# Spreading the last norm rows by TensorE, moving a statistics merge, and 18 scan slots instead of 16

## Chip, cores and metric

The kernel runs on one core of a Trainium2 chip. The metric is the device time of one execution in microseconds (us), median of the runs shown; less is better. All times below are us unless marked otherwise.

## What is computed

The input is x of shape (4, 128, 128, 128), channels second; the 65,536 positions are tokens of 128 channels. First a transformer-like block, token by token, then a recurrent layer over the tokens:

```python
x = x + block(x) + block_transposed(x)     # token-wise, so both give the same: x + 2 t
#   t = ln0(x_norm);  t = t + silu(ln1(t)) @ W_out.T
#   w = ln2(t) @ W_whiten.T;  t = t + sigmoid(w @ W_recep.T) * (relu(w @ W_key.T) ** 2 @ W_value.T)
Wx = ln(tokens) @ W.T                      # the norm before the recurrent layer
Wx = batchnorm over all 65,536 tokens of Wx, with gamma and beta
y  = scan over time: y = sigmoid(Wx_t + y @ V.T)
out = tokens + y
```

The reference scans over 16,384 time steps for each of 4 images. The kernel cuts each image's time into 256 chunks of L = 64 steps that run side by side, and first runs WARM = 12 steps of the chunk before so that each chunk starts with the right state; a comparison at the end tells whether that was enough, and otherwise a serial path runs (it does not in these executions).

## The kernel before, in words

**Names.** A tile is N = 512 tokens, NT = 128 tiles. A scan step needs 1024 columns (NC = 4 images x 256 chunks), two tiles. Two tensors pass through HBM between the stages: `x_prime` (xp, the block's result) and `w_x` (wx, the input of the batch norm).

**Phase 1** is a software pipeline that each engine runs with `phase1`: step m handles tile m - k at stage k (n0 to n10). Steps 0 to 14 and 127 to 137 are written out, those between are a loop of four steps. `live` says whether a stage has a tile in this step; `ring` counts the DMAs of a buffer pair. Each engine does the stages in its own written order and they meet by semaphores only. In the order of one tile's life:
- ScalarE normalizes (L720, L727), TensorE turns and multiplies by W_out (L361, L373), VectorE adds: t1 (L552), turned by TensorE into channel layout.
- The norm of t1 and of xp is applied late: its factor 1/std is one number per token, so in channel layout a row of 512 numbers, the same for all partitions. GpSimd computes two such rows of different tiles together: `rs_b` (L834, pow -0.5) takes tile n's ln2 factor and tile n-4's norm ahead of the recurrent layer (PAIR_B = 4). VectorE transposes it (L527), SP stores four quarters in HBM (`rs_rows`, L273) and loads the row back, the same for all partitions (`rs_bc`, L279). A "row set" k is that of tile k and tile k-4; there are 132.
- VectorE multiplies t1 by its row: y2 (L533). ScalarE and VectorE split y2 into two halves (L711, L556). TensorE multiplies these by the gate weights (`rec`, three products, L366 to L368) and by the four hidden blocks (`hidden(0..3)`, the same lines). ScalarE applies relu (`relu[j]`, L743, L746, L706, L715) and then the square (`hid[j]`, L703, L700, L733, L736) in another buffer. `value(0..3)` (L382) multiplies the four by W_value. VectorE forms rkv (L613) and GpSimd xp = rkv + xt (L819).
- TensorE turns xp (L361) for its statistics on VectorE (`sums("e")`, L484 with ste; `mean_var`, L490), and multiplies it by the folded weights wf_T (L428). VectorE multiplies that by the row from rs_bc: wx (L539), and takes bn_stats of it (L542), which go into `bn_parts`.
- SP stores xp (L276) and wx (L269).

TensorE's order in one step: turn t1, value(0), value(1), rec, turn xp, hidden(0), turn u, hidden(1), value(2), value(3), hidden(2), wf_T product, hidden(3), W_out product. Stages of different tiles stand side by side in it: value(0..3) of tile k-1 and hidden(0..3) of tile k.

**Batch-norm merge.** bn_aggr over the parts of tiles 0 to 119 (`early_moments`, L496) runs on VectorE between its steps 131 and 132; a second one (L625) merges its result with the remaining parts. From it come scale and bias.

**Scan.** Every step has, for each of four groups, a product with V_T (TensorE, L452), an add of the scaled wx (VectorE, L638) and a sigmoid (ScalarE, L766); the state replaces wx in its slot. GpSimd adds it to xp in two halves (L849), SP stores the sum (L326). A slot holds wx and xp of one step (8 KB per partition). Of 16 slots (SLOTS), 7 (AHEAD) lie in memory of their own, `ahead`, and SP loads them during steps 96 to 109 of phase 1; the other 9 lie in `arena`, over phase 1's buffers, and are loaded when the last bn_stats is done. The wx of the last 12 steps has buffers of its own (`tail`). After the store of step s SP loads wx of step s + SLOTS into the same slot (up to step 51), then waits until the store of step s - 2 has landed and loads xp of step s - 2 + SLOTS.

## Time and profile before

| | us |
|---|---|
| runs shown | 1565.27, 1565.84, 1565.9 |
| median | 1565.84 |
| profiled execution | 1565.95 |
| its span (first to last instruction) | 1564.1 |
| around the span | 1.85 |
| busy: TensorE, VectorE, ScalarE, GpSimd | 1439.8, 1353.7, 1333.2, 1133.2 |

The profile is of one execution. PE is TensorE's matmuls, PEld its weight loads, DVE VectorE, ACT ScalarE, POOL GpSimd, SP the queue that issues DMAs. In views with engine columns, the numbers behind the stretch are its length, the busy time of PE, PEld, DVE, ACT and POOL (instructions in brackets), the granted clock of TensorE as a share of 2.4 GHz, the mean share of the 16 DMA engines, and GB/s. Fp32 products are recorded as two matmuls.

### The profile page before, as it was taken

To read this page: it belongs to the slowest core of one execution; us is meant where nothing else is said; L and a number is where in the kernel's file an instruction comes from. 1 tells how busy PE (TensorE), PEld (TensorE's weight loads), DVE (VectorE), ACT (ScalarE), POOL (GpSimd) and SP (SyncE) were. 2 spreads that over 40 slices of the span, in tenths; PEclk is the share of its full clock that TensorE was granted. 3 is DMA by queue.
4 is the path that set the end of the run, shared out by engine and by line. 5 is a ranking of instruction groups with operands and counts; after the bars stand their busy time and mean duration, and the time that the engine had idled before them with its cause. 6 is when DMAs were issued, how large, how long until landed. Compare 5 with 4: busy or idle time off the path is not lost.

```text
span 1564.1 us, 33390 instructions
## 1 busy us (share of the span) xinstructions
PE 1439.8 (92%) x6381; PEld 986.6 (63%) x6381; DVE 1353.7 (87%) x5711; ACT 1333.2 (85%) x2740; POOL 1133.2 (72%) x1052
## 2 busy tenths in 40 slices
PE   4999999999999999999999999999999998696571
PEld 2666666666666666666666666666666664474340
DVE  4799999999999999999999999999999986695464
ACT  3899999999999999999999999999999985595461
POOL 5777777777777777777777777777777763099676
PEclk9999999999999999999999999999999999899996
DMA  2344544554555455555555456666455544999999
GB/s 96 123 148 160 161 156 158 157 156 159 161 161 161 161 160 154 156 159 156 157 158 157 155 161 202 215 202 215 161 160 183 178 153 144 347 371 417 419 404 378
DMA packets 129741, 306.54 MB, mean 196 GB/s; under 512 B 22048, under 2 KB 22176, under 8 KB 129696
## 3 DMA queue, kind: packets, MB, share of 16 engines
q1 hardware_dynamic: 128976, 305.22, 58.4%
q10 hardware_dynamic: 720, 0.86, 0.2%
q14 instruction: 33, 0.27, 0.1%
q8 instruction: 12, 0.20, 0.0%
HBM read 204.80 MB, written 101.20 MB: 196 GB/s over the span
## 4 chain that ended last, share of the span: by engine, by line
PE 85%; DMA 5%; POOL 2%; issue 2%; ACT 2%; DVE 1%; SPq 0%; POOLq 0%; DVEq 0%; ACTq 0%
PE bank L382 28%; PE bank L361 11%; PE bank L366 9%; PE bank L368 9%; PE bank L367 9%; PE bank L373 7%; PE bank L428 7%; PE bank L452 5%; DMA out<-arena 2%; DMA ahead<-w_x 1%; POOL arena L849 1%; ACT tail L766 1%; DMA arena<-w_x 1%; DMA out<-ahead 1%; POOL rs_a L812 0%
## 5 line engine op out<-in xcount | busy, mean ns | idle before, releaser
L382 PE MATMUL bank<-arena,value_T 128*128 128x512 f32 x1024 | 481.6, 593 | 0.0
L823 POOL TENSOR_TENSOR arena<-arena,ln_rows 128x512 f32<-128x512 f32 x128 | 164.7, 1287 | 241.4 <-ACT arena L720 241.4
L484 DVE BATCH_NORM_STATS2 st<-arena 128x6 f32<-128x128 f32 x1536 | 317.2, 273 | 8.4 <-POOL arena L826 8.4
L366 PE MATMUL bank<-y_hi,key_lo 128*128 128x512 f32 x512 | 324.3, 633 | 0.0
L382 PEld LDWEIGHTS bank<-arena,value_T 128*128 128x128 f32 x1024 | 184.3, 190 | 133.6 <-issue 122.7
L361 PE MATMUL bank<-ident,arena 128*128 128x128 f32 x1536 | 233.6, 275 | 15.0 <-ACT arena L727 12.7
L720 ACT ACTIVATE arena<-arena,shift,rs_a 128x128 f32<-128x128 f32 x512 | 209.9, 482 | 21.2 <-DVE shift L546 19.0
L834 POOL TENSOR_TENSOR rs_b<-veps_b,neg_half 128x8 f32<-128x8 f32 x132 | 217.5, 1647 | 10.4 <-POOL veps_b L831 0.2
L812 POOL TENSOR_TENSOR rs_a<-veps_a,neg_half 128x8 f32<-128x8 f32 x129 | 211.4, 1639 | 14.4 <-POOL veps_a L808 6.6
L361 PEld LDWEIGHTS bank<-ident,arena 128*128 128x128 f32 x1536 | 187.9, 142 | 53.3 <-ACT arena L727 17.2
L727 ACT ACTIVATE arena<-arena,shift,rs_a 128x128 f32<-128x128 f32 x512 | 210.2, 484 | 4.1 <-DVE shift L560 4.1
L368 PE MATMUL bank<-y_hi,key_hi 128*128 128x512 f32 x512 | 202.7, 396 | 0.0
L367 PE MATMUL bank<-y_lo,key_hi 128*128 128x512 f32 x512 | 201.9, 394 | 0.0
L826 POOL TENSOR_TENSOR arena<-arena,ln_rows 128x512 f32<-128x512 f32 x128 | 165.4, 1292 | 10.0
L819 POOL TENSOR_TENSOR arena<-arena 128x512 f32<-128x512 f32 x128 | 163.9, 1280 | 7.7 <-PE bank L428 7.7
L484 DVE BATCH_NORM_STATS2 ste<-bank 128x6 f32<-128x128 f32 x512 | 114.1, 285 | 42.3 <-PE bank L361 38.9
L711 ACT ACTIVATE y_hi<-arena 128x512 fp32r<-128x512 f32 x128 | 80.8, 631 | 76.2 <-issue 53.0
L373 PEld LDWEIGHTS bank<-small_T,arena 128*128 128x128 f32 x1024 | 136.1, 194 | 14.9 <-ACT arena L750 4.2
L373 PE MATMUL bank<-small_T,arena 128*128 128x128 f32 x1024 | 138.0, 279 | 2.6 <-ACT arena L750 2.6
L367 PEld LDWEIGHTS bank<-y_lo,key_hi 128*128 128x128 f32 x512 | 98.5, 192 | 60.9 <-issue 60.3
L428 PE MATMUL bank<-arena,wf_T 128*128 128x512 f32 x256 | 131.6, 596 | 5.2 <-DVE arena L539 5.2
L366 PEld LDWEIGHTS bank<-y_hi,key_lo 128*128 128x128 f32 x512 | 97.9, 191 | 61.0 <-issue 60.4
(116 smaller groups left out, 2932.9 us busy)
## 6 DMA issues: line engine op xcount, KB each, us to landing
arena<-rs_rows SPq DMA_DIRECT2D x132, 512.0 KB, 4.9
arena<-in_x_t SPq DMA_DIRECT2D x128, 256.0 KB, 4.7
arena<-in_x_c SPq DMA_DIRECT2D x128, 256.0 KB, 5.2
x_prime<-arena SPq DMA_DIRECT2D x128, 256.0 KB, 2.0
w_x<-arena SPq DMA_DIRECT2D x128, 256.0 KB, 5.0
arena<-x_prime SPq DMA_DIRECT2D x36, 512.0 KB, 10.0
out<-arena SPq DMA_DIRECT2D x36, 512.0 KB, 9.1
ahead<-x_prime SPq DMA_DIRECT2D x28, 512.0 KB, 8.9
```

The lines of the kernel that those rows point to most:

```text
L361: mm = pe.transpose(bank[:, j * C:(j + 1) * C], tile[:, j * C:(j + 1) * C], ident[:, :])
L366: pe.matmul(bank, lo, m_hi, start=True, stop=False)
L367: pe.matmul(bank, hi, m_lo, start=False, stop=False)
L368: return pe.matmul(bank, hi, m_hi, start=False, stop=True)
L373: mm = pe.matmul(bank[:, j * C:(j + 1) * C], tile[:, j * C:(j + 1) * C], weights, start=True, stop=True)
L382: return pe.matmul(p_kv[:, :], value_T[:, j * C:(j + 1) * C], hid[j], start=(j == 0), stop=(j == HB - 1))
L428: pe.matmul(p_wx[:, :], wf_T[:, :], xp[n6 % 2], start=True, stop=True).then_inc(wx_mm, 1)
L484: s_ = dve.bn_stats(st[k][:, 6 * j:6 * j + 6], tile[:, j * C:(j + 1) * C])
L720: s_ = act.activation(xn[:, j * C:(j + 1) * C], x_tok[n0 % 2][:, j * C:(j + 1) * C], ACT.Identity, bias=shift0[:, j:j + 1], scale=rs_a[n0 ...
L727: s_ = act.activation(u[:, j * C:(j + 1) * C], t0[n1 % 2][:, j * C:(j + 1) * C], ACT.Identity, bias=shift1[:, j:j + 1], scale=rs_a[(n1 + P ...
L812: pool.tensor_tensor(rs_a[n0 % 2][:, :], veps_a[:, :], neg_half[:, :], ALU.pow).then_inc(rs_a_ok, 1)
L834: pool.tensor_tensor(rs_b[:, 0:2 * BLK], veps_b[:, :], neg_half[:, :], ALU.pow).then_inc(rs_b_ok, 1)
```

## The change

- SLOTS is 18 and AHEAD 10. So 10 pairs are loaded in phase 1, in steps 96 to 115, and 8 lie in the arena. The room comes from the arena, which loses the four `relu` buffers: relu writes `hid[j]` and the square works in place. The relus wait for the value products that read the same buffer for the tile before (kva_mm, kv_mm). The reserve for DMA descriptors in SBUF is set to 1024 bytes.
- `early_moments` covers tiles 0 to 121 and runs inside VectorE's step 132, behind the mean and variance of tile 125 and ahead of rkv of tile 126.
- Row sets 130 and 131 (factors of tiles 126 and 127) don't go through HBM. GpSimd computes only their four columns. VectorE multiplies the identity by each column (four tensor_scalar of 128 columns), which gives a diagonal; TensorE multiplies a matrix of ones by the four diagonals side by side, so that each partition holds the row. ScalarE copies the two wf_T products from PSUM to SBUF, the last of which goes to a bank of its own and doesn't wait for the wx of the tile before. VectorE multiplies copy by row, and takes bn_stats.

```diff
     PAIR_A, PAIR_B = 1, 4
-    AHEAD = 7
-    SLOTS = 16
+    AHEAD = 10
+    SLOTS = 18
     LN_EPS = 1e-5
-    BN_EARLY, BN_LAG = 120, 11
+    LATE = 2
+    BN_EARLY = 122
...
         xt = tile(4)
-        relu = tile(HB)
         hid = tile(HB)
         recep = tile(2)
         (rkv,) = tile()
         xp = tile(2)
         wx = tile(2)
         assert arena_at[0] * N <= (SLOTS - AHEAD) * 2 * NC
-        key_raw, key_wT, key_g = relu[3], relu[1], relu[2]
-        whiten, rec_wT, rec_g = hid[3][:, 0:C], hid[0][:, 0:C], hid[1][:, 0:C]
+        key_raw, key_wT, key_g = hid[3], hid[1], hid[2]
+        whiten, rec_wT, rec_g = xt[3][:, 0:C], hid[0][:, 0:C], xt[2][:, 0:C]
...
@@ -183,6 +183,10 @@
         def first(base, n):
             return isinstance(base, int) and base + n == 0
+
+        def is_tile(base, n, k):
+
+            return isinstance(base, int) and base + n == k
         def later(base, n):
@@ -209,6 +213,12 @@
         def variances(both):
             return both[:, :].rearrange("p (j t) -> p j t", t=2)[:, :, 1]
+
+        late_wx, late_diag, late_row, late_mm = [xn, xg], [u, gate], [p_u, p_t1], [p_wx, p_hb]
+
+        def late_rs(k):
+
+            return rs_b[:, (2 + k) * BLK:(3 + k) * BLK]
...
                 if live(base, n10):
                     wait(sp, wx_ok, base + n10 + 1)
                     sp.dma_start(half_step(wx_d, base, n10), wx[n10 % 2]).then_inc(wx_stored[n10 % 2], 16)
-                if live(base, n4, PAIR_B):
+                if live(base, n4, PAIR_B - LATE):
...
                 if live(base, n8):
                     wait(sp, xp_ok, base + n8 + 1)
                     sp.dma_start(half_step(xp_d, base, n8), xp[n8 % 2]).then_inc(xp_stored[n8 % 2], 16)
-                if live(base, n4, PAIR_B):
+                if live(base, n4, PAIR_B - LATE):
...
                     hidden(2, p_ha).then_inc(hid_mm[2], 1)
                 if live(base, n6):
                     wait(pe, xp_ok, base + n6 + 1)
-                    wait(pe, wx_ok, base + n6)
-                    pe.matmul(p_wx[:, :], wf_T[:, :], xp[n6 % 2], start=True, stop=True).then_inc(wx_mm, 1)
+                    if is_tile(base, n6, NT - 1):
+                        pe.wait_ge(relu_ok[3], NT)
+                        pe.matmul(late_mm[1][:, :], wf_T[:, :], xp[(NT - 1) % 2], start=True, stop=True).then_inc(wx_mm, 1)
+                    else:
+                        wait(pe, wx_ok, base + n6)
+                        pe.matmul(p_wx[:, :], wf_T[:, :], xp[n6 % 2], start=True, stop=True).then_inc(wx_mm, 1)
...
+            pe.wait_ge(t1_ok, NT)
+            pe.wait_ge(y2_ok, NT)
+            pe.wait_ge(xt_ok, NT)
+            for k in range(LATE):
+                pe.wait_ge(late_diag_ok, k + 1)
+                pe.matmul(late_row[k][:, :], ones[:, :], late_diag[k], start=True, stop=True).then_inc(late_row_mm, 1)
...
                 n0, n1, n2, n3, n4, n5, n6, n7, _, n9, n10 = (m - k for k in range(11))
-                if live(base, n4, PAIR_B):
+                if live(base, n4, PAIR_B - LATE):
...
-                if live(base, n9):
+                if live(base, n9, -LATE):
...
-                if live(base, n10):
+                if live(base, n10, -LATE):
...
                     mean_var("e")
+                if is_tile(base, n7, NT - 3):
+                    early_moments()
...
-            dve.wait_ge(pool_prep, 13)
...
+            dve.wait_ge(pool_prep, 14)
...
-            phase1(dve, step, (BN_EARLY + BN_LAG, early_moments))
+            phase1(dve, step)
+
+            for k in range(LATE):
+                dve.wait_ge(rs_b_ok, NT + PAIR_B - LATE + k + 1)
+                for j in range(BLK):
+                    d = dve.tensor_scalar(late_diag[k][:, j * C:(j + 1) * C], ident[:, :], late_rs(k)[:, j:j + 1], None, ALU.mult)
+                d.then_inc(late_diag_ok, 1)
+            for k in range(LATE):
+                n = NT - LATE + k
+                dve.wait_ge(late_wx_ok, k + 1)
+                dve.wait_ge(late_row_mm, k + 1)
+                dve.wait_ge(wx_stored[n % 2], ring(0, n - 2, 2))
+                dve.tensor_tensor(wx[n % 2], late_wx[k], late_row[k][:, :], ALU.mult).then_inc(wx_ok, 1)
+                dve.wait_ge(wx_ok, n + 1)
+                dve.bn_stats(bn_parts[:, n * 6:n * 6 + 6], wx[n % 2]).then_inc(bn_ok, 1)
...
@@ -696,14 +733,12 @@
                 n0, n1, _, _, n4, n5 = (m - k for k in range(6))
                 if live(base, n5):
                     wait(act, relu_ok[1], base + n5 + 1)
-                    wait(act, kva_mm, base + n5)
-                    act.activation(hid[1], relu[1], ACT.Square).then_inc(hid_ok[1], 1)
+                    act.activation(hid[1], hid[1], ACT.Square).then_inc(hid_ok[1], 1)
                     wait(act, relu_ok[0], base + n5 + 1)
-                    wait(act, kva_mm, base + n5)
-                    act.activation(hid[0], relu[0], ACT.Square).then_inc(hid_ok[0], 1)
+                    act.activation(hid[0], hid[0], ACT.Square).then_inc(hid_ok[0], 1)
                     wait(act, hid_mm[2], base + n5 + 1)
-                    wait(act, hid_ok[2], base + n5)
-                    act.activation(relu[2], p_ha[:, :], ACT.Relu, bias=hid_bias[:, 2:3]).then_inc(relu_ok[2], 1)
+                    wait(act, kv_mm, base + n5)
+                    act.activation(hid[2], p_ha[:, :], ACT.Relu, bias=hid_bias[:, 2:3]).then_inc(relu_ok[2], 1)
...
                 if live(base, n5):
                     wait(act, hid_mm[3], base + n5 + 1)
-                    wait(act, hid_ok[3], base + n5)
-                    act.activation(relu[3], p_hb[:, :], ACT.Relu, bias=hid_bias[:, 3:4]).then_inc(relu_ok[3], 1)
+                    wait(act, kv_mm, base + n5)
+                    act.activation(hid[3], p_hb[:, :], ACT.Relu, bias=hid_bias[:, 3:4]).then_inc(relu_ok[3], 1)
...
                 if live(base, n5):
                     wait(act, relu_ok[2], base + n5 + 1)
-                    wait(act, kv_mm, base + n5)
-                    act.activation(hid[2], relu[2], ACT.Square).then_inc(hid_ok[2], 1)
+                    act.activation(hid[2], hid[2], ACT.Square).then_inc(hid_ok[2], 1)
                     wait(act, relu_ok[3], base + n5 + 1)
-                    wait(act, kv_mm, base + n5)
-                    act.activation(hid[3], relu[3], ACT.Square).then_inc(hid_ok[3], 1)
+                    act.activation(hid[3], hid[3], ACT.Square).then_inc(hid_ok[3], 1)
                 if live(base, n4):
                     wait(act, rec_mm, base + n4 + 1)
                     wait(act, rkv_ok, base + n4 - 1)
                     act.activation(recep[n4 % 2], p_ha[:, :], ACT.Tanh, bias=tanh_half[:, :], scale=0.5).then_inc(recep_ok, 1)
                     wait(act, hid_mm[0], base + n4 + 1)
-                    wait(act, hid_ok[0], base + n4)
-                    act.activation(relu[0], p_hb[:, :], ACT.Relu, bias=hid_bias[:, 0:1]).then_inc(relu_ok[0], 1)
+                    wait(act, kva_mm, base + n4)
+                    act.activation(hid[0], p_hb[:, :], ACT.Relu, bias=hid_bias[:, 0:1]).then_inc(relu_ok[0], 1)
                     wait(act, hid_mm[1], base + n4 + 1)
-                    wait(act, hid_ok[1], base + n4)
-                    act.activation(relu[1], p_hc[:, :], ACT.Relu, bias=hid_bias[:, 1:2]).then_inc(relu_ok[1], 1)
+                    wait(act, kva_mm, base + n4)
+                    act.activation(hid[1], p_hc[:, :], ACT.Relu, bias=hid_bias[:, 1:2]).then_inc(relu_ok[1], 1)
...
             phase1(act, step)
+            for k in range(LATE):
+                act.wait_ge(wx_mm, NT - LATE + k + 1)
+                act.activation(late_wx[k], late_mm[k][:, :], ACT.Copy).then_inc(late_wx_ok, 1)
             act.activation(table_first[:, :], neg_half[:, 0:1], ACT.Sigmoid)
...
+            pool.memset(ones[:, :], 1.0).then_inc(pool_prep, 1)
...
                     wait(pool, var_b, base + n2 + 1)
-                    wait(pool, turned, base + n2)
-                    pool.tensor_tensor(rs_b[:, 0:2 * BLK], veps_b[:, :], neg_half[:, :], ALU.pow).then_inc(rs_b_ok, 1)
-
-            pool.wait_ge(pool_prep, 13)
+                    if isinstance(base, int) and base + n2 >= NT + PAIR_B - LATE:
+                        k = base + n2 - NT - PAIR_B + LATE
+                        wait(pool, turned, NT + PAIR_B - LATE)
+                        pool.tensor_tensor(late_rs(k), veps_b[:, BLK:2 * BLK], neg_half[:, 0:BLK], ALU.pow).then_inc(rs_b_ok, 1)
+                    else:
+                        wait(pool, turned, base + n2)
+                        pool.tensor_tensor(rs_b[:, 0:2 * BLK], veps_b[:, :], neg_half[:, :], ALU.pow).then_inc(rs_b_ok, 1)
+
+            pool.wait_ge(pool_prep, 14)
...
-    nc = bacc.Bacc("TRN2", target_bir_lowering=False, num_devices=1)
+    nc = bacc.Bacc("TRN2", target_bir_lowering=False, num_devices=1, dynamic_dma_scratch_size=1024)
```

## Rows read from the trace of the kernel before

**Rows 1.** The page, 40 slices: busy tenths of TensorE, share of the DMA engines.

```profile
PE   4999999999999999999999999999999998696571
...
DMA  2344544554555455555555456666455544999999
```

**Rows 2.** Busy time of each engine by stretch, without loads ahead, then with them.

```profile
845.00:945.00 100.00, 100.00 (x453) 68.43 (x452) 94.26 (x424) 94.00 (x191) 75.58 (x71) 1.00 0.50 159
945.00:1045.00 100.00, 100.00 (x454) 68.48 (x452) 94.34 (x425) 94.09 (x192) 75.57 (x72) 1.00 0.68 209
```

**Rows 3.** The chain of waits, 1300 to 1310: start us, us, what.

```profile
1300.47 0.23 PE bank L366
...
1304.75 0.69 DVE arena L613
1305.44 3.31 DVE bn_mv L496
...
1309.08 0.70 DVE arena L533
```

**Rows 4.** TensorE's instructions in order of time, 1306 to 1334; idle before in brackets.

```profile
1306.80 1.88 PE L382 MATMUL bank<-arena,value_T 128*128 128x512 f32 x4
1311.66 0.47 PE L366 MATMUL bank<-y_hi,rec_lo 128*128 128x512 f32 x1 [2.97 <-issue]
...
1327.46 1.02 PE L428 MATMUL bank<-arena,wf_T 128*128 128x512 f32 x2
1333.69 2.05 PE L428 MATMUL bank<-arena,wf_T 128*128 128x512 f32 x2 [5.21 <-DVE arena L539]
```

**Rows 5.** The same columns as rows 2, for four microseconds of the drain.

```profile
1312.00:1316.00 4.00, 4.00 (x14) 3.23 (x13) 1.27 (x8) 1.58 (x4) 1.05 (x2) 0.58 0.90 226
```

**Rows 6.** The chain of waits, 1327 to 1342, the end of the drain.

```profile
1327.66 0.90 DVE ste L484 x4
...
1329.53 1.66 POOL rs_b L834
...
1332.48 2.49 DMA rs_rows<-rs_turn
...
1334.99 4.08 DMA arena<-rs_rows
...
1341.07 0.40 DVE bn_mv L625
...
1341.72 0.56 POOL bn_small L841
```

**Rows 7.** SP's DMA issues in order of time, around the first output.

```profile
1354.58 0.43 SPq L288 DMA_DIRECT2D arena<-x_prime  x1
1370.36 0.34 SPq L326 DMA_DIRECT2D out<-ahead  x1
```

**Rows 8.** The columns of rows 2, for two stretches of the scan.

```profile
1540.00:1550.00 10.00, 0.37 (x1) 0.08 (x1) 2.34 (x4) 0.00 (x0) 9.14 (x8) 0.50 0.98 400
1388.79:1499.59 110.80, 72.59 (x301) 51.62 (x299) 62.10 (x148) 61.94 (x149) 94.02 (x77) 1.00 1.03 418
```

**Rows 9.** GpSimd's instructions in order of time, one step of the scan.

```profile
1497.95 2.49 POOL L849 TENSOR_TENSOR arena<-arena 128x512 f32<-128x512 f32 x2 [1.32 <-DMA arena<-x_prime]
```

**Rows 10.** ScalarE's instructions in order of time, the relu of hidden block 2.

```profile
1305.45 0.69 ACT L706 ACTIVATE arena<-bank,hid_bias 128x512 f32<-128x512 f32 x1 [0.55 <-PE bank L368]
```

**Rows 11.** All engines in order of time, 1317.7 to 1321: rkv, transpose, row load.

```profile
1317.76 0.69 DVE L613 SCALAR_TENSOR_TENSOR arena<-arena,bank 128x512 f32<-128x512 f32 x1 [3.02 <-PE bank L382]
...
1318.36 0.20 DVE L527 STREAM_TRANSPOSE rs_turn<-rs_b 128x32 f32<-128x32 f32 x1
...
1320.81 0.36 SPq L279 DMA_DIRECT2D arena<-rs_rows  x1
```

**Rows 12.** Line 279 (row loads), 1300 to 1345: issue to landing.

```profile
DMA to landing us min/median/max: 4.1/4.4/4.7
```

**Rows 13.** Line 617, a tensor_scalar of 128 columns: duration in ns, min/median/max.

```profile
L617 DVE TENSOR_SCALAR center<-ident x1: 227/227/227, 2.0 to 2.0; 128x128 f32<-128x128 f32 x1
```

More of the change, by code:

```diff
@@ L52, in metaformer_kernel @@
         ident = sb("ident", C)
+        ones = sb("ones", C)
         center = sb("center", C)
@@ L153, in metaformer_kernel @@
         bn_dve, bn_pool, bn_ready = sem("bn_dve"), sem("bn_pool"), sem("bn_ready")
+        late_diag_ok, late_row_mm, late_wx_ok = (sem(n) for n in ("late_diag_ok", "late_row_mm", "late_wx_ok"))
         tail_in = sems("tail_in", WARM)
@@ L165, in metaformer_kernel, with phase1 @@
         LOOP_END = (NT - FIRST) // UNROLL * UNROLL
-        def phase1(eng, step, after=None):
+        def phase1(eng, step):
             for i in range(0, FIRST):
@@ L175, in phase1 @@
                 step(0, i)
-                if after and i == after[0]:
-                    after[1]()
         def live(base, n, more=0):
```

## The prediction

> **What bounds the kernel now.** I read the page first: TensorE is busy over 99% of nearly every slice up to slice 33, then thins out, and from slice 35 on the DMA engines are full [rows 1]. So there are three stages with different limits: a loop over tiles bound by matmuls, a drain, and a scan. The change touches each in another way.
>
> The loop: over 100 us TensorE is never idle at full clock; with the load-ahead (209 GB/s) and without it (159) it issues as many matmuls, 454 and 453 [rows 2]. Neither DMA traffic nor ScalarE (94 us busy) ends a wait there.
>
> The drain: in the chain of waits the merge of the batch-norm parts (3.31 us on VectorE) stands between one tile's last product and the y2 of tile 127 [rows 3]. Behind it TensorE sat idle for 2.97 us and then fell to the lower of its two clocks: granted 0.58 over the next four us, so mostly 1.2 instead of 2.4 GHz [rows 4, 5]. The end of the drain is one chain: statistics of the last tile (1327.66), `pow` on GpSimd, transpose, rows out to HBM (2.49), rows back, spread over all partitions (4.08), the product with them, its statistics, the final merge at 1341.07 [rows 6].
>
> The scan: the last load into the arena is issued at 1354.58, the first output leaves at 1370.36 [rows 7]. From 1388.79 on the DMA engines have a share of 1.03 at 418 GB/s [rows 8], and GpSimd, the last engine of a step, waits for loads of x' [rows 9]. DMA is the bound from soon after the first output to the end.
>
> **Relu and square in one buffer.** The same ACTIVATEs are issued; only waits change. The first relus of a tile now wait for the first two value products of the tile before, the others for its last two. TensorE's program has these ahead of the `hidden` products that the relus wait for already: the value products end at 1304.73, where rkv starts, and the relu behind them starts at 1305.45, released by a hidden product [rows 3, 10]. The new wait is over before the old one: 0 us. Its cover is that order on TensorE.
>
> **More pairs ahead, in the loop.** Six more loads of 512 KB on SP's queue, one per tile. A stretch with such loads holds as many matmuls as one without [rows 2]: 0 us. From above they could cost their whole transfer time, 6 x 1.25 = 7.5 us (524 KB at 418 GB/s).
>
> **A, the merge moved.** It goes one step later, behind mean and variance of tile 125. So y2(127) starts at 1305.5 instead of 1309.08. TensorE's value products (1306.80 + 1.88 = 1308.68) cover its way through ScalarE and VectorE, and rec(127) starts at 1308.68, not 1311.66 [rows 3, 4]. From rec to the end of the next value products the undisturbed tile took 4.26 us (1300.47 to rkv at 1304.75); now, at the lower clock, rkv(126) came at 1317.76 [rows 11]. It could start at 1312.96. But the merge is now ahead of it on VectorE: mean and variance of tile 125 end about 2.6 us after rec, at 1311.24; merge and its three small operations take 3.6 (1305.44 to 1309.08, less the transpose, and 732 instead of 720 elements). rkv(126) starts at 1314.86: 1.9 us of the merge don't fit in the gap. Queued behind it are the transpose of row set 129, and on TensorE the value products of tile 127, on GpSimd xp(126). **Gain 2.9 us** of a possible 4.8; from below, if the merge ends two us later still, 1.
>
> **B, to the statistics of the last tile.** Now 1317.76 to 1327.66, 9.9 us [rows 6, 11]. After: transpose of row set 129 at 1315.47; the load back is issued 2.45 later, as now from 1318.36 to 1320.81, and lands 4.1 to 4.7 later [rows 11, 12]: 1322.4. Ahead of the last statistics VectorE still has wx(125), which needs that row, and one bn_stats, 0.6 each: 1323.6. xp(127) isn't later: value products, turn and statistics of 126 to 1319.4, a `pow` on 4 columns to 1320.8, xp 1.28, turn: 1322.8. So 8.8 us, **gain 1.1 us**. What is late next is the one row set that still goes through HBM; should its way out and back take as long as the last set's (`pow` done at 1331.19, landed at 1339.07: 7.9) [rows 6], the gain is 0.3.
>
> **C, the rows spread by TensorE.** Now 1327.66 to 1341.07: 13.4 us [rows 6]. After, from 1323.6: 1.87 to the `pow`, as now (1329.53). On 4 columns it has no row; it lies between 0.56 (one column, L841) and 1.66 (eight) [rows 6], by a straight line 1.02. It ends at 1326.5. Then four tensor_scalar that make the diagonal; one of 128 columns takes 0.23 [rows 13], so 0.9 at most; overlapped like neighbours on that engine, 0.7. Then a 128x512 product: its pair of passes takes 1.02 at full clock, 2.05 at half [rows 4]. ScalarE's copies (0.7 each) are done before. Two products on VectorE and two statistics, 0.6 each, end the chain; the first of these pairs is released at 1327.5. Full clock: final merge at 1330.0, 6.4 us after 1323.6, **gain 7.0 us**. Half clock: 7.9, gain 5.5. With the whole 1.66 and 0.9, 6.2. Which clock? TensorE is idle here for about 1.7, 0.7 and 1.5 us between small pieces. In the drain now the pair at 1327.46 ran at full clock after 2.27 us of idle, and the low clock came after 2.97 and 5.21 [rows 4]. I take the full clock. By the Trainium skill (TensorE: Matmul & The Clock Gate, What's actually happening) the throttled state is the default and activity releases it; by that these two products, with little around them, may run at 1.2 GHz, and the gain would be 1.5 us less: rival 1.
>
> SP loses ten DMAs, which stood ahead of stores only. The sigmoid table load moves behind the copies, 5 us ahead of ScalarE's next work: 0. One memset more on GpSimd at the start lies under the landing of the weights: 0.
>
> **D, the scan.** Between final merge and first output nothing changes: 29.3 us (1341.07 to 1370.36). Fewer arena loads shorten a stretch of loads that ends before the first output [rows 7]: 0. What counts is the number of slots. After the first output there are 64 outputs, 52 - 16 = 36 loads of w_x and 64 - 16 = 48 of x'; with 18 slots 64, 34 and 46. Periods with three transfers go from 36 to 34, those with one from 14 to 16. A period of three is (1499.59 - 1388.79)/29 = 3.82 us, from the output of step 7 to that of step 36, one output alone at 400 GB/s 1.31 [rows 8]: 2 x (3.82 - 1.31) = **5.0 us**. GpSimd isn't the next bound: 2.49 a step and then 1.32 of waiting [rows 9]. By the Trainium skill (DMA: Bandwidth & Descriptors, Where 436 GB/s comes from) the HBM side allows some 358 GB/s per core; a transfer would take 1.46 us and this term would be 5.9. The trace has 418 over 110 us, so it doesn't hold here and the rows decide.
>
> **Sum.** 2.9 + 1.1 + 7.0 + 5.0 = 16.0 us. The profiled execution took 1565.95 (span 1564.1, 1.85 around it), 0.1 above the median of 1565.84. 1565.95 - 16.0 = 1549.95; forecast 1550.0.
>
> **Rivals.** (1) Low clock for the spreading products: 1551.5. For: the clock fell twice in this drain [rows 4]; against: no idle stretch over 1.7 us. 20%. (2) The scan's end isn't set by the number of transfers but by what moves with the steps, SP's wait on an output two steps back or GpSimd: D gives 0, 1555. Against: share 1.03. 10%. (3) The drain finds another wait: set 129 lands late and the merge pushes TensorE to the low clock; A and B give 1 together: 1553. 12%. (4) More: prices at their short ends, `pow` 0.56, and B without the wait for set 129: 1548. 8%. (5) Slower than before: the in-place relus hold up the loop. Place: ScalarE's wait for kva_mm or kv_mm in each of 128 tiles; it decides from 16.0/128 = 0.125 us per tile; at 0.25 the time is 1582. Against: TensorE's order [rows 10]. 2%. (6) The spread doesn't shorten what it is meant to, because the last tile's product, not its row, ends that wait: C gives 2, 1555. 3%.
>
> **How the numbers follow.** The forecast has 45%. The range, 1547.0 to 1555.5, takes in rivals 1 to 4 and the bounds of the unknown prices; outside is what stacks 2 upon 3, the cost of loads in the loop, and 5. About 0.2% (3.1 us) is what a measurement can tell from no change. All cases but 5 and stacked mishaps are faster by more: 0.95; same 0.03; slower 0.02.
>
> **What would show it.** y2(127) right behind rkv(125), and no gap of 3 us on TensorE there; the large BATCH_NORM_AGGREGATE behind ste's, with rkv(126) right after it; 130 loads from rs_rows; two products of `ones`, about 1 us each; final merge near 1330, first output near 1359.4; periods of 3.82 us. The prediction is wrong if a tile of the loop takes over 9.94 us, if the scan's periods change or its outputs don't end 5 us sooner after the first one, or if the final merge isn't at least 9 us earlier.

## The result, and the profile after

| | before | after |
|---|---|---|
| median of 4 runs each, us | 1565.55 (1564.88 to 1565.9) | 1551.96 (1550.98 to 1553.61) |
| profiled execution, us (span) | 1565.95 (1564.1) | 1550.98 (1549.2) |
| start of the final merge, us | 1341.07 | 1330.98 |
| first output issued, us | 1370.36 | 1360.24 |
| first output to the end of the span, us | 193.74 | 188.96 |

The ratio is 0.9916, with an interval of 0.9903 to 0.9928. The medians are 13.6 us apart, the two profiled executions 15.0 (the profiled one after was the fastest of its four). The forecast was 1550.0 with a range of 1547.0 to 1555.5.

**The loop.** Busy time by stretch of the kernel after, with the columns of [rows 2]:

```profile
845.00:945.00 100.00, 100.00 (x452) 68.42 (x452) 94.31 (x423) 93.96 (x192) 75.47 (x71) 1.00 0.51 158
945.00:1045.00 100.00, 100.00 (x453) 68.34 (x451) 94.35 (x421) 94.09 (x192) 75.79 (x71) 1.00 0.66 210
```

These stand beside [rows 2]: TensorE is never idle, 452 and 453 matmuls against 453 and 454. Neither the relus in one buffer nor the loads ahead take time here.

**The drain, VectorE** (start us, us, line, operation; in brackets the idle time before and what ended it):

```profile
1304.94 0.65 DVE L554 TENSOR_TENSOR arena<-bank,arena 128x512 f32<-128x512 f32 x1
...
1310.75 3.43 DVE L517 BATCH_NORM_AGGREGATE bn_mv<-bn_parts 128x2 f32<-128x732 f32 x1
...
1314.35 0.68 DVE L636 SCALAR_TENSOR_TENSOR arena<-arena,bank 128x512 f32<-128x512 f32 x1
1314.94 0.20 DVE L548 STREAM_TRANSPOSE rs_turn<-rs_b 128x32 f32<-128x32 f32 x1
...
1322.58 0.69 DVE L560 TENSOR_TENSOR arena<-bank,arena 128x512 f32<-128x512 f32 x1 [2.64 <-DMA arena<-rs_rows]
...
1323.79 0.88 DVE L505 BATCH_NORM_STATS2 ste<-bank 128x6 f32<-128x128 f32 x4
...
1325.73 1.85 DVE L648 TENSOR_SCALAR arena<-ident,rs_b 128x128 f32<-128x128 f32 x8
1328.22 0.69 DVE L655 TENSOR_TENSOR arena<-arena,bank 128x512 f32<-128x512 f32 x1 [0.64 <-issue]
...
1330.98 0.33 DVE L662 BATCH_NORM_AGGREGATE bn_mv<-bn_parts 128x2 f32<-128x39 f32 x1
```

y2(127), at 1304.94, no longer waits for the merge. The merge (L517) now lies between mean and variance of tile 125 and rkv(126) (L636). wx(125) (L560) is what waits, for row set 129. Behind the last tile's statistics (1323.79) come the diagonals, and two pairs of product and statistics to the final merge.

**TensorE** in the same stretch, the columns of [rows 4]:

```profile
1315.08 1.98 PE L392 MATMUL bank<-arena,value_T 128*128 128x512 f32 x4 [0.38 <-DVE arena L636]
...
1321.71 0.66 PE L371 MATMUL bank<-ident,arena 128*128 128x128 f32 x4 [1.64 <-POOL arena L856]
1323.42 1.56 PE L442 MATMUL bank<-arena,wf_T 128*128 128x512 f32 x2 [1.05 <-DVE arena L560]
1324.77 1.91 PE L439 MATMUL bank<-arena,wf_T 128*128 128x512 f32 x2
1326.73 2.25 PE L469 MATMUL bank<-arena,ones 128*128 128x512 f32 x4
```

The 2.97 us gap of [rows 4] is gone: rec(127) starts at 1307.97, while the value products ahead of it, from 1306.26 on, are not yet through. The 0.38 is another, new wait: the value products of tile 127 wait for rkv(126), which stands behind the merge. The clock by stretch (the third figure from the right is the granted clock):

```profile
1310.00:1314.00 4.00, 4.00 (x14) 2.29 (x13) 3.81 (x7) 3.21 (x5) 1.85 (x2) 1.00 0.74 262
1324.00:1326.00 2.00, 2.00 (x4) 0.59 (x2) 1.81 (x11) 0.60 (x1) 0.56 (x2) 0.50 0.75 292
1326.00:1328.00 2.00, 1.96 (x4) 0.72 (x4) 1.46 (x7) 1.26 (x2) 0.67 (x1) 0.67 0.03 7
1328.00:1332.00 4.00, 0.98 (x3) 0.15 (x1) 3.15 (x6) 0.82 (x2) 0.41 (x1) 1.00 0.56 146
```

Where [rows 5] had 0.58 there is 1.00. But from 1324 on the clock is at its lower level, 1.2 GHz, for about three us: the products of `wf_T` take 1.56 and 1.91 instead of 1.02.

**The chain of waits** of the kernel after, its last pieces before the final merge (start us, us, what), against [rows 6]:

```profile
1316.50 1.50 DMA rs_rows<-rs_turn
1318.02 4.48 DMA arena<-rs_rows
1322.58 0.70 DVE arena L560
1323.42 1.56 PE bank L442 x2
1324.98 1.71 PE bank L439 x2
1326.73 0.45 PE bank L469
1327.18 0.39 DVE arena L648 x2
1327.57 0.64 issue
...
1330.98 0.34 DVE bn_mv L662
```

One round trip of a row set is left in it. Behind it the chain runs through TensorE, then over the last of VectorE's diagonals and 0.64 us for which the profile names nothing, but not through GpSimd's `pow`, which ran from 1325.65 to 1326.67. How much of the end is TensorE's depends on its clock; see numbers 5 and 9.

**The scan** (columns of [rows 8]), 29 periods with three transfers:

```profile
1379.12:1489.79 110.67, 75.55 (x315) 53.90 (x313) 65.20 (x155) 65.15 (x156) 98.38 (x81) 1.00 1.03 418
```

As in [rows 8] the share is 1.03 at 418 GB/s, and a period is 110.67/29 = 3.82 us. By the kernel's order of loads there are two fewer of them.

**Where the time went.** All marks relative to the start of y2(126) on VectorE, the last one that both kernels reach alike (1296.83 before, 1296.29 after), from the profiled executions:

| | rkv(126) | rkv(127) | statistics of 127 | final merge | merge to first output | first output to end |
|---|---|---|---|---|---|---|
| before | 20.93 | 27.04 | 30.83 | 44.24 | 29.29 | 193.74 |
| after | 18.06 | 22.97 | 27.50 | 34.69 | 29.26 | 188.96 |

The gains: to rkv(126) 2.87; from there to the statistics 9.90 - 9.44 = 0.46; from there to the final merge 13.41 - 7.19 = 6.22; to the first output 0.03; in the scan 4.78. With the 0.54 us by which y2(126) itself came earlier that is 14.9, the difference of the spans.

### The profile page after: what moved, and what is told of

Same layout as the page of the kernel before. It is cut to its first block, busy times and chain, and to the rows that moved or that the text cites. A ratio compares the mean times of both kernels' runs of the same rounds, so it can differ in the third digit from the quotient of the medians.

```text
span 1549.2 us, 32885 instructions
## 1 busy us (share of the span) xinstructions
PE 1439.3 (93%) x6385; PEld 985.4 (64%) x6385; DVE 1354.0 (87%) x5717; ACT 1334.8 (86%) x2742; POOL 1131.6 (73%) x1053
## 4 chain that ended last, share of the span: by engine, by line
PE 86%; DMA 5%; POOL 2%; issue 2%; ACT 1%; DVE 1%; SPq 0%; POOLq 0%; DVEq 0%; ACTq 0%
PE bank L392 28%; PE bank L371 11%; PE bank L376 10%; PE bank L378 10%; PE bank L377 9%; PE bank L383 7%; PE bank L442 7%; PE bank L473 4%; DMA out<-ahead 2%; DMA arena<-w_x 2%; DMA out<-arena 1%; POOL ahead L891 1%; ACT tail L802 1%; POOL rs_a L849 0%; DMA arena<-rs_rows 0%
## 5 line engine op out<-in xcount | busy, mean ns | idle before, releaser
L371 PE MATMUL bank<-ident,arena 128*128 128x128 f32 x1536 | 232.8, 274 | 13.6 <-ACT arena L762 12.0
L876 POOL TENSOR_TENSOR rs_b<-veps_b,neg_half 128x8 f32<-128x8 f32 x130 | 214.2, 1648 | 10.3 <-POOL veps_b L868 0.2
```

The lines of the kernel that those rows point to most:

```text
L371: mm = pe.transpose(bank[:, j * C:(j + 1) * C], tile[:, j * C:(j + 1) * C], ident[:, :])
L876: pool.tensor_tensor(rs_b[:, 0:2 * BLK], veps_b[:, :], neg_half[:, :], ALU.pow).then_inc(rs_b_ok, 1)
```

## The experiments

Each is the kernel after with one edit, unless said otherwise. The marks are those of the table above; whole times are medians, and each ratio is against runs of the kernel before on the same chip (1565.10 for the first four, 1565.11 for the next four, 1565.53 for the last four).

**1. Sixteen slots again, eight pairs ahead.**

```diff
-    AHEAD = 10
-    SLOTS = 18
+    AHEAD = 8
+    SLOTS = 16
```

> The changed kernel with SLOTS 16 and AHEAD 8 (8 slots in the arena, as changed). Slot theory: what shortens the scan is two slots more, not pairs loaded ahead; after the first output there are 148 transfers again and the scan from first output to the end is 193.7 us as before the change, 4.8 us longer than the changed kernel's 189.0; whole kernel 1556 to 1557. Rival (the scan's end moves with the steps, or with the pairs ahead): within 1 us of the changed kernel, or halfway.

Measured: 1557.69 (0.9951, 0.9938 to 0.9965). The drain is the same (final merge +34.54), the scan takes 193.53, as before the change (193.74). So D is the slots': 4.57 us between these two profiles. Number 1 also has two pairs fewer ahead; number 2 shows what one pair does.

**2. Eighteen slots, but nine pairs ahead instead of ten.**

```diff
-    AHEAD = 10
+    AHEAD = 9
```

> The changed kernel with 9 pairs ahead instead of 10, 18 slots kept (9 in the arena). Slot theory: two transfers more in the stretch before the first output, where DMA has 5 us to spare: no difference, first output to end 189.0, whole within 0.5 us of the changed kernel. Pairs theory: 2.5 us slower.

Measured: 1552.4 (0.9914, 0.9899 to 0.9928), no different from the kernel after. The scan took 187.60, one of 187.6 to 189.4 for all kernels with 18 slots. So a pair more or less ahead brings nothing that shows in the whole.

The profile of this kernel, whose code in the drain is that of the kernel after, shows something else: the statistics of 127 come at +28.35 instead of +27.50, since row set 129 landed later (transposed at 1318.90, landed at 1327.32, so 8.42 us instead of 7.56), and the final merge at +36.59 instead of +34.69. The lower clock lasted to the end of the products of `ones`, which took 3.75 us instead of 2.25:

```profile
1331.54 3.75 PE L469 MATMUL bank<-arena,ones 128*128 128x512 f32 x4 [0.83 <-DVE arena L648]
```

From the statistics to the final merge it takes 8.24 us here, so in this execution rival 1 of the prediction was nearly all true (7.9 by its half-clock sum).

**3. The merge back in its old place**, with the spread rows and the slots kept.

```diff
-    BN_EARLY = 122
+    BN_EARLY, BN_LAG = 120, 11
...
-                if is_tile(base, n7, NT - 3):
-                    early_moments()
...
-            phase1(dve, step)
+            phase1(dve, step, (BN_EARLY + BN_LAG, early_moments))
```

> The changed kernel with the merge of tiles 0 to 119 back between steps 131 and 132. My theory (term A): TensorE's gap of 3 us and its low clock come back, rkv(126) about 2.9 us later, but the row set of tile 125 and what follows is then ahead of its need, so the whole is 2 to 3 us slower. Rival: the drain is held by something else (landing of the last row set), within 0.5 us.

TensorE of this kernel, the columns of [rows 4]:

```profile
1306.41 1.88 PE L394 MATMUL bank<-arena,value_T 128*128 128x512 f32 x4
1311.27 0.77 PE L378 MATMUL bank<-y_hi,rec_lo 128*128 128x512 f32 x1 [2.98 <-issue]
1311.83 0.63 PE L379 MATMUL bank<-y_lo,rec_hi 128*128 128x512 f32 x1
...
1316.10 2.53 PE L394 MATMUL bank<-arena,value_T 128*128 128x512 f32 x4
```

The gap of 2.98 us is back, and with it the lower clock behind it (0.63 for a product that takes 0.39 at full clock). rkv(126) comes at +22.23 instead of +18.06, the statistics of 127 at +31.86 instead of +27.50, the final merge 4.06 us later. Whole: 1554.64 (0.9938, 0.9925 to 0.9951).

That 4.06 lies so close to the 4.0 that I had for A and B is partly luck. rkv(126) is 4.17 us late, not 2.9, and 1.3 us later than in the kernel before: the lower clock lasted longer, granted 0.50, 0.50 and 0.65 in the three stretches of 2 us from 1312 on, against 0.67, 0.50 and 0.98 in the kernel before. And the end of this drain ran at full clock, 6.89 us from statistics to final merge instead of 7.19. Between the kernels before and after, A and B together measured 3.33.

**4. No row set spread by TensorE.**

```diff
-    LATE = 2
+    LATE = 0
...
-                    if is_tile(base, n6, NT - 1):
+                    if LATE and is_tile(base, n6, NT - 1):
```

> The changed kernel with all 132 row sets through HBM again (LATE 0). My theory (term C, measured 6.2 us in the chain of the changed kernel): 6 us slower than the changed kernel, final merge at 1337. Rival (the rows are not on the path): within 1 us.

Measured: 1557.94 (0.9953, 0.9941 to 0.9966). From the statistics of 127 to the final merge 12.89 us, not 7.19: C is worth 5.7 us here, 6.22 against the kernel before.

**5. TensorE kept busy through the end of the drain.** Four products whose result nobody reads fill its waits.

```diff
+            def filler(cols):
+                pe.matmul(p_hc[:, 0:cols], ident[:, :], value_T[:, 0:cols], start=True, stop=True)
...
+                if is_tile(base, n6, NT - 2):
+                    filler(N)
...
+                if is_tile(base, n6, NT - 3):
+                    pe.wait_ge(relu_ok[1], NT)
+                    filler(N)
+                    filler(N // 2)
...
+            filler(N)
```

> The changed kernel with fillers on TensorE in the drain: products of 128x512 and 128x256 behind the wf_T product of tile 125, one of 128x512 ahead of that of tile 126, one ahead of the two products of ones; nobody reads them. Clock theory (rival 1 of the prediction, seen in part in the changed kernel: granted 0.50 and 0.67 from 1324 to 1328): the wf_T products of tiles 126 and 127 take 1.0 instead of 1.6 and 1.9, final merge 1 to 1.5 us earlier after the last tile's statistics (6.0 instead of 7.2). Rival (VectorE's eight tensor_scalar of 1.85 us and ScalarE's copies hold the rows): no change of the 7.2, or a little more by the fillers' own time.

```profile
1322.58 1.10 PE L447 MATMUL bank<-arena,wf_T 128*128 128x512 f32 x2 [0.26 <-DVE arena L570]
1323.51 1.02 PE L444 MATMUL bank<-arena,wf_T 128*128 128x512 f32 x2
```

These are the products that took 1.56 and 1.91 (TensorE's instructions of this kernel). The granted clock stays at 1.00 up to the final merge. Statistics of 127 to final merge: 6.83 instead of 7.19. In the whole time it is lost in the spread: 1553.34 (0.9925, 0.9911 to 0.9938).

That the unread products kept the clock up is not shown. Number 9 has the drain of the kernel after without them, and TensorE's same idle stretches there, yet its clock stayed at 1.00 as well:

```profile
1322.03 0.66 PE L371 MATMUL bank<-ident,arena 128*128 128x128 f32 x4 [1.63 <-POOL arena L862]
1323.70 1.10 PE L448 MATMUL bank<-arena,wf_T 128*128 128x512 f32 x2 [1.01 <-DVE arena L566]
1324.63 1.02 PE L445 MATMUL bank<-arena,wf_T 128*128 128x512 f32 x2
1327.01 2.02 PE L475 MATMUL bank<-arena,ones 128*128 128x512 f32 x4 [1.35 <-DVE arena L654]
```

Its 6.89 us from statistics to final merge confirm what the clock costs, though: 0.3 to 0.4 us against the 7.19 of the kernel after, and 1.35 against number 2, where the clock was low for longer.

**6. The merge in three parts**, of 40, 41 and 41 tiles, at three steps, each going on from the sum of the part ahead of it.

```diff
+            MERGES = {NT - 5: (0, 40), NT - 4: (40, 81), NT - 3: (81, BN_EARLY)}
...
-                dve.bn_aggr(bn_mv[:, :], bn_parts[:, 0:6 * BN_EARLY]).then_inc(bn_dve, 1)
+                dve.bn_aggr(bn_mv[:, :], bn_parts[:, max(6 * lo - 3, 0):6 * hi]).then_inc(bn_dve, 1)
...
+                if isinstance(base, int) and base + n7 in MERGES:
+                    early_moments(*MERGES[base + n7], 4 * sorted(MERGES).index(base + n7))
```

> The changed kernel with the early merge in three parts (tiles 0 to 39, 40 to 80, 81 to 121) that stand ahead of the statistics of tiles 123, 124 and 125, where VectorE is idle for 1.2, 1.9 and 1.5 us. Theory: the 1.9 us by which the merge sticks out are gained at rkv(126), and as the row set of tile 125 is turned right behind rkv(126), all that follows is 1.9 us earlier. Rival: the loaded-back row of tile 125 lands no earlier, or the parts don't fit their gaps, gain under 0.5.

Measured: rkv(126) at +16.11 instead of +18.06, final merge at +32.71 instead of +34.69. The first part of the merge lies ahead of y2(126) and makes that 0.09 late, so the gain is 1.9. The 1.9 us by which I said the merge doesn't fit in its gap are there, and can be had. Whole: 1551.54 (0.9907, 0.9892 to 0.9922), which doesn't show them; see "Two places where executions differ" below.

**7. wx(125) behind the statistics of tile 127**, so that these don't queue behind the wait for row set 129.

```diff
-                if live(base, n9, -LATE):
+                if live(base, n9, -LATE) and not is_tile(base, n9, NT - 3):
...
+                if is_tile(base, n9, NT - 3):
+                    wait(dve, wx_mm, base + n9 + 1)
...
+                    dve.tensor_tensor(wx[n9 % 2], p_wx[:, :], rs_bc[(n9 + PAIR_B) % 2][:, N:2 * N], ALU.mult).then_inc(wx_ok, 1)
```

> The changed kernel with the wx of tile 125 (which waits for the row set through HBM until 1322.5) behind the mean and variance of tile 127 on VectorE. Theory B (that wait holds the last statistics): statistics of tile 127 at 1322.4 instead of 1323.8, final merge up to 1.4 us earlier. Rival (TensorE's chain: its wf_T product of tile 126 waits for the wx of tile 125, then the one of 127, then the two products of ones): final merge 0.5 to 1 us later, though the statistics are earlier.

TensorE, then VectorE of this kernel:

```profile
1327.11 1.24 PE L442 MATMUL bank<-arena,wf_T 128*128 128x512 f32 x2 [2.24 <-DVE arena L614]
1328.14 1.91 PE L439 MATMUL bank<-arena,wf_T 128*128 128x512 f32 x2
1329.85 2.63 PE L469 MATMUL bank<-arena,ones 128*128 128x512 f32 x4
```

```profile
1331.71 0.69 DVE L661 TENSOR_TENSOR arena<-arena,bank 128x512 f32<-128x512 f32 x1 [2.47 <-issue]
```

The statistics of 127 came 1.4 us earlier (+26.11), the final merge 0.99 later (+35.68). VectorE now waits 2.47 us with its diagonals ready: the `wf_T` product of tile 126 writes the bank that wx(125) reads (L614), the one of 127 and those of `ones` stand behind it on TensorE, and all of that runs at the low clock. Whole: 1555.25 (0.9926, 0.991 to 0.994).

**8. The same, with a bank of its own for the `wf_T` product of tile 126.**

```diff
-        late_wx, late_diag, late_row, late_mm = [xn, xg], [u, gate], [p_u, p_t1], [p_wx, p_hb]
+        late_wx, late_diag, late_row, late_mm = [xn, xg], [u, gate], [p_u, p_t1], [p_ha, p_hb]
...
-                    if is_tile(base, n6, NT - 1):
+                    if is_tile(base, n6, NT - 1) or is_tile(base, n6, NT - 2):
```

> The kernel of e7 with the wf_T product of tile 126 in a bank of its own too, so that it does not wait for the wx of tile 125. TensorE-chain theory: that frees what e7 lost, final merge 1 to 1.5 us earlier than in the changed kernel. Rival: VectorE's own work (statistics, wx, eight tensor_scalar) is the limit, as the changed kernel within 0.5 us.

```profile
1324.01 1.88 PE L440 MATMUL bank<-arena,wf_T 128*128 128x512 f32 x4
1327.91 2.47 PE L470 MATMUL bank<-arena,ones 128*128 128x512 f32 x4 [2.02 <-DVE arena L655]
```

Both `wf_T` products run back to back without waiting for VectorE, and TensorE waits for the diagonals, not they for it. Final merge +33.83: 1.85 us earlier than in 7, 0.86 than in the kernel after, and 0.51 than in number 9. So in the profile of the kernel after, at the lower clock, it is mainly TensorE's chain, wx(125), two `wf_T` products, `ones`, that sets the end of C. At full clock it isn't: in number 9 TensorE waits 1.35 us for the diagonals (last line under number 5). Whole: 1551.51 (0.9912, 0.9897 to 0.9927).

**9. Products in the gap behind the loop.** Three unread products on TensorE where it leaves the loop over tiles, and its loop ends one pass earlier.

```diff
-            phase1(pe, step)
+            phase1(pe, step, LOOP_END - UNROLL)
...
+                if is_tile(base, n4, 122):
+                    for _ in range(3):
+                        filler(N)
```

> The changed kernel, but TensorE leaves its loop four steps earlier than the other engines, and in the step in which VectorE and SP are held up behind their loops' end (TensorE idle for 3.1 us) it runs three products of 128x512 that nobody reads. Theory (the spread of the runs comes from that idle stretch: in some executions the clock is 0.5 for 2.5 to 6 us behind it, and y2(126) starts at 1296.3 to 1300.3): y2(126) at 1296.3 within 0.5, granted 1.00 up to 1300, runs between 1550 and 1551.5. Rival (the spread comes from the start of the kernel, where one profile shows 0.5 from 20 to 40 us, or from the scan): spread as before, 1551 to 1554.

Measured: 1550.73 (0.990, 0.9884 to 0.9915). TensorE's idle time there is 0.54 us instead of 3.11, its clock 1.00 throughout. y2(126) came at 1296.62, as in the kernel after (1296.29), since VectorE and ScalarE stand still as well. The four runs lie from 1548.66 to 1552.48, no closer together than those of the kernel after, so the theory that the lower clock behind the exit makes the spread fell, and its rival held.

**10. What 6 and 8 point to, together:** the merge in three parts, the bank, and the first diagonal and its product put ahead of the last tile's statistics.

```diff
+                if is_tile(base, n6, NT - 2):
+                    pe.wait_ge(t1_ok, NT)
+                    pe.wait_ge(late_diag_ok, 1)
+                    pe.matmul(late_row[0][:, :], ones[:, :], late_diag[0], start=True, stop=True).then_inc(late_row_mm, 1)
...
+                if is_tile(base, n6, NT - 1):
+                    diagonal(0)
```

> e6 and e8 together (merge in three parts; wx of tile 125 behind the last statistics; own bank for the wf_T product of tile 126), and the first of the two diagonals and its product of ones ahead, while VectorE waits for tile 127. If each term is its own: final merge 34.7 - 2.0 - 0.9 - 0.6 = 31.2 us after y2(126), whole 1548.5. Rival (they gain the same wait twice, the landing of row set 129): 32.5, whole 1549.8.

Measured: **1547.94** (1547.66 to 1550.5; 0.9891, 0.9876 to 0.9906), the shortest of all, 4 us under the kernel after. VectorE of this kernel:

```profile
1318.91 1.87 DVE L535 TENSOR_SCALAR arena<-ident,rs_b 128x128 f32<-128x128 f32 x4 [0.51 <-POOL rs_b L891]
1320.70 0.68 DVE L577 BATCH_NORM_STATS2 bn_parts<-arena 128x6 f32<-128x512 f32 x1
1321.31 0.87 DVE L510 BATCH_NORM_STATS2 ste<-bank 128x6 f32<-128x128 f32 x4
...
1324.21 0.87 DVE L535 TENSOR_SCALAR arena<-ident,rs_b 128x128 f32<-128x128 f32 x4
1325.00 0.68 DVE L673 TENSOR_TENSOR arena<-arena,bank 128x512 f32<-128x512 f32 x1
```

Of the first four, one took 1.28 us where the others took 0.28. GpSimd formed xp(127) over the same time, from 1318.85 to 1320.11, and number 11 shows the same; that the one held up the other is not tested. From the statistics (+25.83) to the final merge (+32.39) it takes 6.56 us. The gains of 6 and 8 don't add up in full: the merge was expected at +31.2, or at +32.5 if both get the same wait out of the way twice, and the second is what came.

**11. Number 10 with the products of number 9.**

> e10 with the fillers of e9. If both theories hold: whole 1547 to 1548 and a narrow spread. If e9's falls: as e10.

Measured: 1550.25 (0.990, 0.9885 to 0.9915), 2.3 above number 10. Its four runs lie within 1.1 us (1549.6 to 1550.73), those of number 10 within 2.8. The products at the exit don't shorten the kernel.

**12. The kernel before, with relu and square in one buffer and nothing else.**

```diff
-                    act.activation(hid[1], relu[1], ACT.Square).then_inc(hid_ok[1], 1)
+                    act.activation(hid[1], hid[1], ACT.Square).then_inc(hid_ok[1], 1)
...
-                    wait(act, hid_ok[0], base + n4)
-                    act.activation(relu[0], p_hb[:, :], ACT.Relu, bias=hid_bias[:, 0:1]).then_inc(relu_ok[0], 1)
+                    wait(act, kva_mm, base + n4)
+                    act.activation(hid[0], p_hb[:, :], ACT.Relu, bias=hid_bias[:, 0:1]).then_inc(relu_ok[0], 1)
```

> The kernel before with relu and square in one buffer and the new waits, nothing else of the change (16 slots, 7 ahead). My theory: 0, TensorE never idle in the loop, 453 matmuls per 100 us, whole within 1 us of 1565. Rival 5 of the prediction: the relus wait for the value products, a tile takes over 9.95 us, 1570 or more.

Measured: 1567.12 over 11 runs against 1565.53 over 15 (1.001, 1.0001 to 1.0019): 1.6 us slower. Busy time by stretch, the columns of [rows 2], in the loop and behind it:

```profile
945.00:1045.00 100.00, 100.00 (x453) 68.36 (x451) 94.27 (x421) 94.03 (x192) 75.69 (x71) 1.00 0.65 210
1266.00:1272.00 6.00, 2.89 (x9) 1.49 (x8) 3.14 (x7) 2.67 (x8) 2.52 (x2) 0.85 0.86 291
1272.00:1276.00 4.00, 4.00 (x15) 3.23 (x14) 2.41 (x17) 3.04 (x6) 0.75 (x2) 0.50 0.02 6
```

Inside the loop it costs nothing, 453 matmuls in 100 us with no idle time, and its drain is that of the kernel before to 0.02 us (final merge +44.26 against +44.24). What this profile has lost is lost where the engines leave the loop, 3.14 us; up to there it was 1.0 us ahead. That is one profile against one; that the 1.6 us of the medians arise at the same place is likely, but not shown.

## Two places where executions differ

**The exit of the loop over tiles.** From y2(123) to y2(124) it takes 12.93 us in the kernel before, 13.32 after and 16.07 in number 12, where the next step takes 9.95 in all three (9.94 before). On VectorE, the kernel before and then the kernel after:

```profile
1269.57 1.07 DVE L556 TENSOR_TENSOR y_lo<-arena,y_hi 128x512 fp32r<-128x512 f32 x1 [2.03 <-issue]
```

```profile
1269.70 1.33 DVE L577 TENSOR_TENSOR y_lo<-arena,y_hi 128x512 fp32r<-128x512 f32 x1 [3.10 <-issue]
```

"issue" means that the profile shows nothing that it waited for. TensorE stands idle too, in the six us from 1266 on for 1.77 us before (4.23 busy of 6.00) and for 3.11 after (2.89 busy), the latter in number 12 as well:

```profile
1266.00:1272.00 6.00, 4.23 (x24) 2.78 (x23) 3.97 (x7) 2.91 (x7) 3.76 (x3) 1.00 0.65 211
```

```profile
1266.00:1272.00 6.00, 2.89 (x11) 1.45 (x10) 2.78 (x7) 2.67 (x8) 2.52 (x2) 1.00 0.87 292
```

(the kernel before, then after). What follows the idle time differs. Of the thirteen profiles with relu and square in one buffer, seven (after, 3, 4, 5, 9, 10, 11) kept the clock at 1.00 and take 13.3 us for this step; three (1, 6, 8) take 14.7 to 14.9, and three (2, 7, 12) 16.0 to 16.2, and in these six the clock fell to 0.50 behind the idle time, in number 12 for four us (above), in number 2 from 1272 to 1278. That is the 2.8 us between 13.32 and 16.07. Of the kernel before there is one profile, so whether its 12.93 is the rule is not known. Why the stretch became longer is open. Transfers are denser there after (a share of 0.87 against 0.65), but in number 2 the share is 0.65 as before and TensorE still stood idle for 2.86 us; two packets of instructions, on a queue of their own, took 0.8 to 1.1% of the DMA engines' time from 1262 to 1275 against 0.4% before. That the engines waited for their code behind those transfers is a suspicion, which no experiment tested.

**The first steps.** The y2 near 50 us lies at 49.6 to 50.1 in all profiles, the next one anywhere from 58.83 (number 10) to 60.88 (number 11), 60.69 before and 59.65 after; the steps behind it keep the distance. Of number 10's lead over the kernel after 0.8 us come from there, and of the 2.3 us between numbers 11 and 10 some 2. Numbers 10 and 11 have the same code there, so it varies from one execution to another; its source wasn't looked for.

These two make up most of the spread of the whole times, and are why the parts were measured by marks within the drain and not by whole times. An effect under two us doesn't show in a median of four.

**The marks vary too.** Four of the kernels have the same code in the drain. rkv(126) lies at +18.05 or +18.06 in all of them, what follows does not:

| | statistics of 127 | final merge | between |
|---|---|---|---|
| after | 27.50 | 34.69 | 7.19 |
| 1 | 27.18 | 34.54 | 7.36 |
| 2 | 28.35 | 36.59 | 8.24 |
| 9 | 27.45 | 34.34 | 6.89 |

The first column follows the landing of row set 129, the last one TensorE's clock. From the final merge to the first output it takes 29.1 to 29.3 us in the three profiles with 16 slots and 29.3 to 30.4 in the eleven with 18, 0.6 more on average; from there to the end 193.5 to 193.7 and 187.6 to 189.4, 5.1 less on average. Each part in the sum below is the difference of two single profiles. B's 0.46 and differences of a few tenths are within this spread; A's 2.9 and C's, 5.2 to 6.5 with the four values above, are not.

## Why the prediction came out as it did

**The bound of each stage: right.** The loop stayed at 453 matmuls per 100 us, the scan at 1.03 and 418 GB/s. By an estimate from the Trainium skill's 358 GB/s per core (DMA: Bandwidth & Descriptors, Where 436 GB/s comes from) D would have been 5.9; the periods stayed at 3.82 with 418 GB/s, so the trace disagrees with that bound here, and the term measured 4.78.

**A: right.** 2.9 predicted, 2.87 measured; rkv(126) predicted at 1314.86, less the 0.54 by which the drain began earlier 1314.32, and it came at 1314.35. That 1.9 us of the merge don't fit in the gap was shown by number 6, which gained 1.98. That the gap and the lower clock behind it came from the merge's place was shown by number 3, which got both back.

**B: right in its mechanism, over-sized.** 1.1 predicted, 0.46 measured; the same code gave 0.77, -0.39 and 0.50 in 1, 2 and 9, so its size is less than what one execution differs from another. The step is "the load back is issued 2.45 later": it was issued 3.08 later (1314.94 to 1318.02), as the four pieces on their way out landed only at 1318.00. The way of set 129 took 7.56 us from transpose to landing, not 6.9, between the two ends that I had (6.9 and 7.9). That wx(125) waits for it is what the profile shows, and that this wait held the last statistics is what number 7 shows, where they came 1.4 us earlier without it.

**C: over-sized by 0.8.** 7.0 predicted, 6.22 measured; from the statistics to the final merge 7.19 instead of 6.4. `pow` ended 2.88 after the statistics' start (2.9 predicted; its 1.02 on 4 columns was right to the hundredth, and the four of a diagonal take 4 x 0.23). What I missed is what stands between: the first pair came 0.5 us late. 0.3 of it is TensorE's chain from wx(125), which ran at half its clock and so became the later one; at full clock (9) the pair still comes 0.2 late, and there TensorE waits for VectorE's diagonals. The failed step is "I take the full clock": I had watched idle stretches one by one, none over 1.7 us. The clock fell behind idle stretches of 1.64 and 1.05 with 0.66 us of work between them, but in number 9 it did not fall behind 1.63 and 1.01 with the same work between. The idle time alone doesn't decide it, and what does is open. Rival 1 was thus true in part and by execution: low in three of four profiles with this code, it cost 0.3 to 0.5 us in two of them (after and 1, against 9) and 1.35 in number 2, against the 1.5 that I had for it. By the Trainium skill activity is what releases the throttle (TensorE: Matmul & The Clock Gate, What's actually happening); number 5, at 1.00 with its waits filled, agrees, but number 9 was at 1.00 with them unfilled, so no run here decides it. The other 0.26: two pairs took 2.76 us, not 2.5.

**D: right.** 5.0 predicted, 4.78 measured (193.74 to 188.96), and 4.57 lost by number 1. Rival 2, that the number of transfers doesn't set the scan's end, is out. "Between final merge and first output nothing changes" holds for the pair before and after (0.03), but not over all profiles, where 18 slots go with 0.6 us more there; why is open.

**More pairs ahead: right, 0.** Number 2, and the loop's rows.

**Relu and square in one buffer: wrong by 1.6 us, probably at a place that I didn't look at.** "0 us" holds for the loop, and for the wait on the value products; rival 5's mechanism doesn't show there. But number 12 is 1.6 us slower. I had argued from a stretch of the loop and from the drain, not from the seam between them, where the kernel before had 2.03 us of idle time on VectorE that nothing explained.

**The sum.** 16.0 predicted. In marks the parts give 2.87 + 0.46 + 6.22 + 0.03 + 4.78 = 14.4; the medians are 13.6 apart. The misses were all on one side: 0.6 in B, 0.8 in C, 0.2 in D, and the seam. The measured 1551.96 lies closer to rival 1's 1551.5 than to the forecast of 1550.0, but only 0.3 to 0.4 us of the distance are the clock's in the profile. Two of the signs that I had set for being wrong are met to the letter, for they had no margin: a tile takes 9.95 us, not 9.94, in both kernels, and the outputs end 4.78 us sooner, not 5.

## What to carry to other kernels

Follow a chain to its end on every engine, and at both levels of TensorE's clock: once one link is short, another engine's order (here TensorE's, two products behind a bank that VectorE still reads) is the wait, and moving work ahead of it loses (7) until that link is cut (8). Work that sticks out of a gap can be cut to fit several gaps (6). Measure small parts by marks within a stage, and by more than one profile: a median of a few whole runs can't tell 2 us of 1550 here, a single mark behind a transfer or a clock change not 1, and an unexplained "issue" wait at a seam of the program is a place where an unrelated edit can cost time.

## What the hardware showed that I had not expected

- TensorE's clock fell to 1.2 GHz behind idle stretches of 1.64 and 1.05 us with 0.66 us of matmuls between them, and stayed at 2.4 GHz in another execution of the same drain behind 1.63 and 1.01 us (9). The same idle time can go either way.
- Where the engines leave the loop over tiles, VectorE stood still for 2.0 us before and 3.1 after, TensorE for 1.8 and 3.1, and in six of fourteen profiles the lower clock followed and made the step 1.4 to 2.8 us longer (1, 2, 6, 7, 8, 12).
- Reading and writing together, the 16 DMA engines of this one core moved 418 GB/s for 110 us, before and after.
